# Graph attention kernel: TensorE's transpose of the scans' result at step 14 of a chunk

### Which function is being tuned?

```python
q = (x @ Wq + bq).reshape(n, H, C)          # k, v alike
e = (edge_attr @ We).reshape(-1, H, C)
kj = k[src] + e
vj = v[src] + e
logits = jnp.einsum('ehc,ehc->eh', q[dst], kj) / np.sqrt(C)
m = jax.lax.stop_gradient(jax.ops.segment_max(logits, dst, num_segments=n))
ex = jnp.exp(logits - m[dst])
denom = jax.ops.segment_sum(ex, dst, num_segments=n)
a = ex / (denom[dst] + 1e-16)
agg = jax.ops.segment_sum(vj * a[:, :, None], dst, num_segments=n)
return agg.reshape(n, H * C) + x @ Ws + bs
```

### What does the change do?

TensorE's transpose of `Df` and the product with `Ym`, with the waits ahead of them, are issued at step 14 of the chunk in place of step 13: behind step 13's lagged product and step 14's products into `ps`.

```diff
-                        if j == 13:
+                        if j == 14:
                             pe.wait_ge(s_D, c)
                             pe.wait_ge(s_Y, c)
                             need(pe, s_ex, c - 1)
                             nc.tensor.transpose(ET, Df[:, :], g.ident[:, :])
                             nc.tensor.matmul(FM, g.ones[:, :], Ym[:, :], start=True, stop=True).then_inc(s_et, 1)
```

### What does the profiler show before the change?

One profiled execution on the slowest core, in us unless ns is written; L12 is line 12 of the kernel. 1 busy time (PEld: TensorE's weight loads), 2 busy tenths in 40 slices (PEclk: granted clock), 3 DMA queues, 4 the chain that ended last, 5 costly groups with the idle time before them and its releaser, 6 DMA issues. The chain is left out here.

```text
span 4574.8 us, 104277 instructions
## 1 busy us (share of the span) xinstructions
PE 4201.0 (92%) x19602; PEld 3432.8 (75%) x19603; DVE 3702.4 (81%) x8323; ACT 2954.6 (65%) x10407; POOL 2764.8 (60%) x2804
## 2 busy tenths in 40 slices
PE   7989999999999999979899999999999999559994
PEld 4557788788788888846678887887887888459893
DVE  6549999999899999955499999998999999644443
ACT  2217788788778778841168887887787888634231
POOL 1027777777677777700277777776777777244465
PEclk9989999999999999989999999999999999779997
DMA  5548777777777777735587777776777777342244
GB/s 134 162 149 225 215 222 216 210 217 219 205 215 218 210 219 218 205 96 165 173 235 216 219 222 205 223 216 201 219 217 210 217 221 214 117 150 97 95 139 122
DMA packets 577383, 874.82 MB, mean 191 GB/s; under 512 B 110389, under 2 KB 442229, under 8 KB 576598
## 3 DMA queue, kind: packets, MB, share of 16 engines
q0 software_dynamic: 150656, 488.11, 36.3%
q1 hardware_dynamic: 383536, 331.31, 25.0%
q10 hardware_dynamic: 42534, 48.33, 3.4%
HBM read 782.54 MB, written 84.87 MB: 190 GB/s over the span
## 5 line engine op out<-in xcount | busy, mean ns | idle before, releaser
L958 POOL DMA_INDIRECT edge_kv<-kvD,edge_ix x1760 | 1738.2, 988 | 830.4 <-issue 522.0
L1005 ACT ACTIVATE edge_w<-edge_vj,edge_ex 128x64 f32<-128x64 f32 x7040 | 1857.0, 335 | 431.9 <-PE edge_pa L1046 282.6
L1023 PE MATMUL edge_ps<-edge_We,edge_ea 112*128 112x256 f32 x7040 | 1848.9, 385 | 51.5 <-DMA edge_ea<-ea_t_dram 20.4
L1023 PEld LDWEIGHTS edge_ps<-edge_We,edge_ea 112*128 112x128 f32 x7040 | 1326.3, 191 | 299.8 <-issue 63.3
L1046 PE MATMUL edge_pa<-edge_w,edge_oh 128*128 128x260 f32 x3520 | 1101.0, 395 | 81.9 <-DVE acc L1080 44.1
L1027 PE MATMUL edge_ps<-acc,edge_oht 128*128 x3520 | 1059.4, 382 | 0.5 <-issue 0.5
L1046 PEld LDWEIGHTS edge_pa<-edge_w,edge_oh 128*128 128x128 f32 x3520 | 624.4, 190 | 281.7 <-ACT edge_w L1007 107.8
L1080 DVE TENSOR_TENSOR acc<-acc,edge_pa 128x260 f32 x1760 | 731.8, 416 | 101.9 <-PE edge_pa L1046 52.9
L1027 PEld LDWEIGHTS edge_ps<-acc,edge_oht 128*128 128x128 f32 x3520 | 676.6, 192 | 96.7 <-issue 1.2
L1126 DVE TENSOR_TENSOR edge_kj<-edge_kv,edge_ps 128x512 f32<-128x512 f32 x880 | 599.4, 681 | 136.6 <-PE edge_ps L1027 85.6
L1158 DVE TENSOR_TENSOR edge_prod<-edge_kj,edge_ps 128x512 f32<-128x512 f32 x880 | 598.7, 680 | 0.0
(11 more groups left out here) (265 smaller groups left out, 3797.0 us busy)
## 6 DMA issues: line engine op xcount, KB each, us to landing
edge_ea<-ea_t_dram SPq DMA_DIRECT2D x1760, 112.0 KB
edge_kb<-relD SPq DMA_DIRECT2D x178, 160.0 KB
edge_kv<-kvD,edge_ix POOLq DMA_INDIRECT x1760
ffn_xr<-xsD SPq DMA_DIRECT2D x112, 128.0 KB
ysD<-ffn_yo SPq DMA_DIRECT2D x112, 128.0 KB
kvD<-open_kvs ACTq DMA_DIRECT2D x49, 256.0 KB
kvD<-mid_kvs ACTq DMA_DIRECT2D x49, 256.0 KB
edge_pen<-penD SPq DMA_DIRECT2D x352, 32.0 KB
```

The costliest lines, as they stand in the source:

```text
L958: nc.gpsimd.indirect_dma_start(out=kv[:, j % HT, :], out_offset=None, in_=g.kvD, in_offset=bass.IndirectOffsetOnAxis(ap=ix[:, h, j % HT:j ...
L1005: nc.scalar.activation(w[:, j % 4, h * CA:h * CA + C], vj[:, slot, h * C:(h + 1) * C], ACT.Copy, scale=ex[:, x, h, k:k + 1])
L1023: nc.tensor.matmul(ps[:, j % 4, 0:D], ea[:, j % HT, k, :], We[:, k, :], start=(k == 0), stop=(k == 1))
```

### How long did it take before?

| | us |
|---|---|
| median of 3 runs (lowest to highest) | 4577.21 (4574.35 to 4587.15) |
| profiled execution, its own time | 4576.7 |
| its span in the profile | 4574.8 |
| PE busy in the span | 4201.0 (92%) |
| DVE busy | 3702.4 (81%) |
| ACT busy | 2954.6 (65%) |
| PE busy in 400 to 1800 us (layer 1's loop) | 1356.79 of 1400.00 |
| DVE busy there | 1323.09 |
| ACT busy there | 1116.73 |

### What was predicted before the run?

The prediction took TensorE to set the pace in the edge loop. New waits of 131 us less 50.0 us of old ones gave 81 us more, 4577 + 81 = 4658 us, range 4605 to 4700 us.

### What happened to the run time?

Run time went up by 2.9%.

The changed kernel takes 4707.19 us (median of 8 runs, 4698.09 to 4726.35), the kernel before 4573.99 us in the same session: 1.029 times, 95% interval 1.027 to 1.0311, or 133 us more. The profiled execution took 4717.76 us, its span is 4715.9 us.

What follows compares the result with a forecast made beforehand.

Steps and rivals of the forecast that it cites:

- TensorE sets the pace: Edge loop: TensorE repeats a step of seven matmuls in about 1.74 us without a gap.
- its delays are paid 88 times: Edge loop: what delays TensorE is paid in full, 88 times, one close per chunk and layer.
- 1.91 - 0.42 = 1.49 us too late, 131 us: Step 16: transpose starts 1.91 us later, slack 0.42 us, so TensorE newly waits 1.49 us for w, 88 times: 131 us.
- the `w` of step 15 would just come in time: Step 15: ScalarE's w still comes in time after the change, if barely.
- 50.0 us of TensorE's waits ahead of the transpose would be gone: Step 13: waits for VectorE's Df (34.5 us) and an unnamed cause (15.5 us) should go, at most 50.0 us.
- TensorE's other waits might absorb a little: TensorE's other waits, for VectorE's accumulation, may absorb a little of the loss; no size given.
- A rival: Step 16: more slack in most chunks, little waiting, 50.0 us come back: about 4530 us; faster by over 0.3%, chance 0.08.

Runs made afterwards that it cites:

- the run without the stall: The changed kernel with ScalarE's one-hot matrix issued at step 15 ahead of its wait for the transposed result: 4772.73 us, ratio 1.0065 to the kernel before.

### Why was the prediction wrong: the cost was found, the gain was not there?

The main cause of the 133 us is a new wait of TensorE at step 16. ScalarE makes the exponentials, `w` of step 15, a one-hot matrix and `w` of step 16 one behind the other, 5.5 us from the start of the transpose. The transpose comes a step later, so that `w` is late: step 16 (from one lagged product's start to the next) lasts 3.39 us in place of 1.75, and its product starts 0.06 us after the `w`. With the one-hot matrix, and nothing else, moved ahead of ScalarE's wait, the changed kernel fell from 4876.17 to 4772.73 us on a chip where the kernel before takes 4741.46: 103 us of a loss of 135. (In the kernel before the same move gained 18 us, so the late `w` is worth 85 to 103 us.)

Point by point:

- That TensorE sets the pace, and that its delays are paid 88 times: borne out in most steps, with 88 x 1.56 = 137 us more over the chunks and nearly the same busy time (4201.0 and 4210.4 us). It is not so at step 13, which took 2.63 us before the change against 1.74 of an undisturbed step: there VectorE's addition sets the pace. (A step has eight matmul instructions, not seven.)
- That the `w` of step 16 would be 1.91 - 0.42 = 1.49 us too late, 131 us: right in mechanism and nearly in size. The slack was 0.43 us (median of 82 chunks), and step 16 grew by 1.64 us, 144 us.
- That the `w` of step 15 would just come in time: right, with 0.27 us to spare on average.
- That 50.0 us of TensorE's waits ahead of the transpose would be gone: this step failed, twice. The figure was misread: it adds the idle time ahead of the transposes' weight loads to that ahead of their matmuls, and these overlap; the matmuls had idled 19.7 us, 26 times, and with that the sum would have been 4688 us. And the wait did not go away. It left the transpose's line and turned up at the next instruction that waits for VectorE, the lagged product of step 13, ahead of which TensorE stood idle 16 us before and 72 us after. That product needs VectorE's addition of step 11, which VectorE runs right behind `Ym`; it starts 0.16 us after the addition's end, on average, in both kernels. The transpose had stood in a wait that TensorE had to spend anyway, and its time was hidden there: the 56 us more are about the 19.7 us of old waits and the 0.41 us, 88 times, that the transpose and the small product cost once they stand elsewhere (an estimate from the step lengths of the runs that differ by the change alone). Step 13 went from 2.63 to 2.76 us, and steps 14 and 15, where the two instructions are now exposed, took 0.36 and 0.13 us more. With the transpose moved only behind step 13's product, the kernel before became 42 us slower and nothing came back; a part of that is a `w` of step 16 that comes late there too (step 16 1.98 us). With ScalarE's one-hot matrix ahead of its wait in both kernels, step 16 took 1.74 us in both and the change alone still cost 43 us. With VectorE's `Df`, `dl` and `Ym` put behind the addition, step 13 of the changed kernel shrank from 3.87 to 3.01 us (two chips on which the kernel before takes the same time), which shows that the order of that program set 0.86 us of it.
- That TensorE's other waits might absorb a little: too small. The fifteen other steps gave back 0.81 us a chunk, 71 us; TensorE waits less for VectorE there, mostly at steps 19, 0, 1, 4 and 9. That VectorE catches up during the stall at step 16 is the likely reason; the run without the stall, in which steps 19, 0 and 9 are longer again, agrees.

The books, per chunk: the forecast had -0.57 us for the waits and +1.49 us for the stall, 0.92 us or 81 us in all. Measured were +0.62 us at steps 13 to 15, +1.64 us at step 16, +0.10 us at step 17 and -0.81 us elsewhere, about 1.56 us. The term that put the time above the range, whose end was 4700 us, is the gain of 50.0 us booked for a wait with a second owner. Without it the sum would have been 4577 + 131 = 4708 us, beside 4707.19 measured; that agreement would have been luck, as it leaves out both the time lost at steps 13 to 15 and the time given back elsewhere, which nearly cancel.

A rival was that ScalarE's chain had more slack in most chunks than in the one that was read. It had not: nine chunks in ten had 0.59 us or less.

### What carries over to other kernels?

Before an idle time is booked as a gain, see that it is counted once (the idle time ahead of a weight load and ahead of its matmul overlap), and look for what the next instruction of that engine waits for: if it waits for the same producer, a few instructions further on in its program, the wait only changes its name, and the work that stood in it becomes visible. When a hand-over is moved later, follow the receiver's chain to the first thing that the sender takes back, and compare the shift with the slack there; the slack of one chunk was a good measure here. A producer's work that does not depend on the hand-over (the one-hot matrix here) belongs ahead of the wait for it.

### What did the runs show of the hardware that was not expected?

The kernel before took 4574 us on the first chip and 4742 us on two others, 3.7% more, with the change within 0.1% of the same ratio (1.029 and 1.0283). There is no trace of the kernel before from those chips; in the run that differs from it only by the one-hot matrix ahead of ScalarE's wait, VectorE's addition that makes kj waited longer and oftener, under a releaser that the profile cannot name. First the kernel before on the first chip, then that run (us, times, longest; 300 to 4100 us):

```profile
DVE edge_kj L1126 <- remote: 21.7, 11, 5.4
```

```profile
DVE edge_kj L1126 <- remote: 87.9, 54, 7.1
```

That addition has two producers, TensorE's products and the gathered rows. In all 54 of these waits TensorE's products had been finished for 1.6 us or more (median 3.6 us), where an addition that TensorE releases starts 0.04 us after them. So it waited for the rows; why they come later on these chips stays open. 51 of the 54 waits stand at step 10, just ahead of `Df` and of the addition that TensorE needs at step 13. All waits there that came over 1 us after TensorE's products make 116 us in that run and 26 us in the kernel before on the first chip, 1.0 us a chunk more; step 13 takes 3.76 and 2.63 us.

In some chunks a wait of about 2 us of TensorE was followed by its lower clock. In one chunk of the changed kernel with the one-hot matrix ahead of the wait, the lagged product of step 13 waited 2.17 us for VectorE's addition; soon after its start the granted clock (PEclk, the first share behind the busy times) went to a half for over 2 us, and the transpose took 0.42 us in place of 0.27. The stretches 1026.9 to 1029.5 (the wait), 1030.6 to 1032, 1032 to 1033 and 1034 to 1040 us:

```profile
1026.90:1029.50 2.60, 0.55 (x3) 0.15 (x1) 2.21 (x7) 1.66 (x2) 0.01 (x1) 1.00 0.67 204
...
1030.60:1032.00 1.40, 1.40 (x5) 1.09 (x4) 1.40 (x4) 0.00 (x0) 1.23 (x2) 0.50 0.61 182
1032.00:1033.00 1.00, 1.00 (x6) 0.74 (x4) 1.00 (x3) 0.00 (x0) 0.78 (x1) 0.50 0.66 172
...
1034.00:1040.00 6.00, 6.00 (x29) 5.25 (x28) 4.76 (x10) 6.00 (x31) 3.07 (x4) 1.00 0.63 171
```

The half is 1.2 GHz and the full 2.4 GHz. The Trainium skill's page "TensorE: Matmul & The Clock Gate", part 1, lists these two as the states of the clock gate, and the trace agrees (0.50 and 1.00). The transpose was slow in this way in 32 of 88 chunks of that run and in 9 of 88 of the changed kernel on the first chip. So part of step 14's mean there (2.30 us, median 2.16) is the clock and not the two instructions.
